# Expert shares travel with the rows and are applied per expert tile; the tail adds halves on GpSimd and transposes one pair ahead

### Which function is being tuned?

```python
logits = xn @ moe_gate_w + moe_gate_b
topw, topi = jax.lax.top_k(logits, K)                 # K = 2
topw = jax.nn.softmax(topw, axis=-1)
w_dense = jnp.sum(jax.nn.one_hot(topi, E, dtype=xn.dtype) * topw[..., None], axis=-2)
h = _gelu(jnp.einsum('bsd,edh->ebsh', xn, ew1) + eb1[:, None, None, :])
eo = jnp.einsum('ebsh,ehd->ebsd', h, ew2) + eb2[:, None, None, :]
moe_out = jnp.einsum('ebsd,bse->bsd', eo, w_dense)
for i in range(NROT):                                 # NROT = 3
    moe_out = moe_out @ expm(gens[i])
combined = jnp.concatenate([abel_out, moe_out], axis=-1)
gate = jax.nn.sigmoid(combined @ gc_w + gc_b)
mixed = abel_out * (1.0 - gate) + moe_out * gate
return residual + mixed
```

### What does the change do?

The softmax share of each of a row's two experts is worked out in the attention stage and sent with the row, in two unused columns. In the expert stage VectorE picks the share of each slot, ScalarE multiplies the expert's bias by it, and the eviction multiplies the product by it and adds that bias. The share buffer of a tile is written with the back index, so the back index of tile t+2 now comes after the eviction of tile t. In the tail GpSimd adds the two halves, and TensorE transposes pair j+1 before it multiplies pair j. The last dense gelu and its sums, and the extra column of R, are moved ahead of the last evictions.

```diff
 # GpSimd, tail
+            for j in range(PAIRS):
+                p = j % 2
+                pool.wait_ge(s_pair_ld[j], 32)
+                if j > 1:
+                    pool.wait_ge(s_m_tr, j - 1)
+                pool.tensor_tensor(moe[p][:, 0:2, :], G[:, 3 * j:3 * j + 2, 0:D], G[:, 3 * j:3 * j + 2, D:2 * D], ALU.add)
+                pool.tensor_tensor(moe[p][0:PROWS, 2, :], G[0:PROWS, 3 * j + 2, 0:D], G[0:PROWS, 3 * j + 2, D:2 * D],
+                                   ALU.add).then_inc(s_mix, 1)
...
 # TensorE, tail
+            turn_moe(0, 0)
             for j in range(PAIRS):
-                rotate(j, j % 2, j == 0)
+                if j < PAIRS - 1:
+                    turn_moe(j + 1, (j + 1) % 2)
+                rotate(j, j % 2)
...
 # ScalarE, attention
+            def shares(c, p):
+                act.wait_ge(s_gap_ready, c + 2)
+                act.activation(share[:, p, :], gap[:, p, :], ACT.Exp).then_inc(s_shares, 1)
...
 # ScalarE, expert stage
+            def bias(t, p):
+                e = act.value_load(exi[0:1, bass.ds(t, 1)], min_val=0, max_val=E - 1)
+                act.wait_ge(s_back_to, t + 1)
+                after(act, s_eo_ready, t - 1)
+                act.activation(eb2w[p][:], eb2[:, bass.ds(e, 1), :].rearrange("p a n -> p (a n)"), ACT.Copy,
+                               scale=wrow[p][:, 0:1]).then_inc(s_eb2w, 1)
...
                     t = 2 * i + (2 + p)
                     tokT_out(t + 2, p)
+                    bias(t, p)
                     gelu(t + 1, 1 - p)
...
 # VectorE, attention (find_slots)
+                dve.wait_ge(s_shares, c + 2)
+                step(dve.tensor_scalar(gap[:, p, :], share[:, p, :], 1.0, None, ALU.add))
+                step(dve.reciprocal(xrow[p][:, :, D + 3], gap[:, p, :]))
+                dve.scalar_tensor_tensor(out=xrow[p][:, :, D + 4], in0=share[:, p, :], scalar=-1.0,
+                                         in1=xrow[p][:, :, D + 3], op0=ALU.add, op1=ALU.mult)
...
 # VectorE, expert stage (where_back, then down_out)
                 dve.wait_ge(s_second, t + 1)
+                dve.scalar_tensor_tensor(out=wrow[p][:], in0=second[p][:], scalar=tok[p][:, D + 4:D + 5],
+                                         in1=tok[p][:, D + 3:D + 4], op0=ALU.mult, op1=ALU.add)
                 dve.tensor_tensor(backi[:, bass.ds(t, 1)], tok[p][:, D + p:D + p + 1], second[p][:],
                                   ALU.add).then_inc(s_back_to, 1)
...
-                e = dve.value_load(exi[0:1, bass.ds(t, 1)], min_val=0, max_val=E - 1)
+                dve.wait_ge(s_eb2w, t + 1)
                 dve.wait_ge(s_down_mm, t + 1)
                 after(dve, (s_back0, s_back1)[p], stored)
-                dve.tensor_tensor(eo[p], ps[:, 4 + p, 0:D], eb2[:, bass.ds(e, 1), :].rearrange("p a n -> p (a n)"),
-                                  ALU.add).then_inc(s_eo_ready, 1)
+                dve.scalar_tensor_tensor(out=eo[p], in0=ps[:, 4 + p, 0:D], scalar=wrow[p][:, 0:1], in1=eb2w[p][:],
+                                         op0=ALU.mult, op1=ALU.add).then_inc(s_eo_ready, 1)
...
                     t = 2 * i + (2 + p)
+                    down_out(t, p, 16 * i + 16)
                     where_back(t + 2, p, 16 * i + 48)
-                    down_out(t, p, 16 * i + 16)
...
 # VectorE, tail: the weighting is gone
-            mix(0, 0)
             for j in range(PAIRS):
                 p = j % 2
-                if j < PAIRS - 1:
-                    mix(j + 1, 1 - p)
```

More of the change, by code:

```diff
@@ L101, in early_fusion_program @@
         R = sb("R", [128, 2, RG])
-        AW = 33760
+        AW = 30736
         arena = sb("arena", [128, AW])
@@ L220, in early_fusion_program @@
         rowid = sb("rowid", [128, TILES])
-        gap, wt1, wt2, zab, zmo = (sb(n, [128, TILES]) for n in ("gap", "wt1", "wt2", "zab", "zmo"))
+        zab, zmo = (sb(n, [128, TILES]) for n in ("zab", "zmo"))
+        gap = sb("gap", [128, 2, 3])
+        share = sb("share", [128, 2, 3])
+        wrow = [sb(f"wrow{k}", [128, 1]) for k in range(2)]
+        eb2w = [sb(f"eb2w{k}", [128, D]) for k in range(2)]
         cnti = sb("cnti", [128, E], I32)
@@ L325, in early_fusion_program @@
         s_gap_ready = sem("gap_ready")
-        s_gates = sem("gates")
+        s_shares = sem("shares")
+        s_eb2w = sem("eb2w")
         s_sent0 = sem("sent0")
@@ L348, in early_fusion_program @@
         s_r_wide = sem("r_wide")
-        s_weights_ready = sem("weights_ready")
-        s_weighted = sem("weighted")
         s_mix = sem("mix")
@@ L981, in _, with turn_moe @@
             down(t + 1, 1, eb_)
-            def rotate(j, p, peeled):
-                mb = 2 + 3 * p
+            def turn_moe(j, p):
                 pe.wait_ge(s_mix, j + 1)
-                if not peeled:
+                if j:
                     pe.wait_ge(s_mT_cp, j)
@@ L995, in rotate @@
                 last.then_inc(s_m_tr, 1)
+            def rotate(j, p):
+                mb = 2 + 3 * p
                 pe.wait_ge(s_mT_cp, j + 1)
-                if isinstance(j, int):
-                    after(pe, s_mr_ev, j - 1)
-                else:
+                if j > 1:
                     pe.wait_ge(s_mr_ev, j - 1)
@@ L1112, in round_ @@
                 pg = (k - 1) % 4
+                if k == 1 and not first:
+                    shares(j - 2, par)
                 if not no_prev:
@@ L1158, in _ @@
                 y_out(q + gp, gp, (PAIRS - 1) % 2, 3)
+            shares(PAIRS - 2, 0)
             c = PAIRS - 1
@@ L1169, in _ @@
             copy(eb1T[:], ps[:, 7, 0:4 * E]).then_inc(s_eb1_cp, 1)
-            act.wait_ge(s_gap_ready, PAIRS)
-            act.activation(wt2[:], gap[:], ACT.Exp).then_inc(s_gates, 1)
+            shares(PAIRS - 1, 1)
             for g in range(3):
@@ L1201, in gelu @@
                 last.then_inc(s_gelu, 1)
+            def bias(t, p):
[4 more added lines that the diff above has]
+                               scale=wrow[p][:, 0:1]).then_inc(s_eb2w, 1)
             act.wait_ge(s_eb1_cp, 1)
             act.wait_ge(s_experts_ready, 2)
+            act.wait_ge(s_ld_eb2, 16)
             tokT_out(0, 0)
@@ L1207, in _ @@
             gelu(0, 0)
+            bias(0, 0)
             tokT_out(2, 0)
             gelu(1, 1)
+            bias(1, 1)
             tokT_out(3, 1)
@@ L1219, in _ @@
             t = SLOT_TILES - 2
-            gelu(t + 1, 1)
+            bias(t, 0)
             act.activation(pre_all[:, SLOT_TILES // 2 - 2:TILES, 0:D], pre_all[:, SLOT_TILES // 2 - 2:TILES, 0:D],
                            ACT.Gelu).then_inc(s_abel_done, 1)
+            gelu(t + 1, 1)
+            bias(t + 1, 1)
             act.preload_act_table_set("natural_log_exp_and_others")
@@ L1232, in gate @@
                 act.activation(zg[:, 3 * p:3 * p + 3], zg[:, 3 * p:3 * p + 3], ACT.Exp, scale=-1.0).then_inc(s_z_exp, 1)
[L1234 to L1246, removed]
             turned(0, 0)
-            for j in range(PAIRS - 2):
+            for j in range(PAIRS - 1):
                 turned(j + 1, (j + 1) % 2)
                 gate(j, j % 2)
-                weighted(j + 2, j % 2)
-            turned(PAIRS - 1, 1)
-            gate(PAIRS - 2, 0)
             gate(PAIRS - 1, 1)
@@ L1382, in pick_experts @@
                 step(last)
-                dve.tensor_tensor(gap[:, bass.ds(3 * c, 3)], best[:, :, 1], best[:, :, 0],
-                                  ALU.subtract).then_inc(s_gap_ready, 1)
+                dve.tensor_tensor(gap[:, p, :], best[:, :, 1], best[:, :, 0], ALU.subtract).then_inc(s_gap_ready, 1)
                 for u in range(3):
@@ L1405, in find_slots @@
                 dve.tensor_copy(slots[p][:], slotf[:]).then_inc(s_slots_ready, 1)
-            FIND_STEPS = 2
+            FIND_STEPS = 4
             first_rows = lambda t: h_all[0:ROWS[t % 3], t, :]
@@ L1496, in _ @@
             dve.memset(counts[:], 0.0)
+            dve.memset(gap[:], 0.0).then_inc(s_gap_ready, 1)
             step(dve.tensor_scalar(less[:], em8[:], float(E), ident[:, 0:1], ALU.add, ALU.mult))
@@ L1590, in _ @@
             dve.tensor_copy(EX[:, 1], ps[:, 6, :].rearrange("p (k n) -> p k n", k=2)).then_inc(s_rmul_ev, 1)
+            down_out(0, 0, 0)
             where_back(2, 0, 32)
-            dve.wait_ge(s_ld_eb2, 16)
-            down_out(0, 0, 0)
             dve.wait_ge(s_rmul, 2)
             dve.tensor_copy(R[:, :, 0:D], ps[:, 7, :].rearrange("p (k n) -> p k n", k=2)).then_inc(s_fin_ready, 1)
+            for k in range(2):
+                step(dve.tensor_tensor_reduce(ysum[:, 0, :], ps[:, 7, k * D:(k + 1) * D], gcw[:, D:2 * D], 1.0, 0.0,
+                                              ALU.mult, ALU.add, zmo[:, k:k + 1]))
+            dve.tensor_copy(R[:, :, D], zmo[:, 0:2]).then_inc(s_r_wide, 1)
+            down_out(1, 1, 0)
             where_back(3, 1, 32)
-            down_out(1, 1, 0)
             moebase = step.base + step.n
@@ L1608, in _ @@
             step.loop(moebase + 2 * (SLOT_TILES // 2 - 2))
```

(4 more changed lines are left out.)

### What does the profiler show before the change?

One profiled execution on the slowest core, in us unless ns is written; L12 is line 12 of the kernel. 1 busy time (PEld: TensorE's weight loads), 2 busy tenths in 40 slices (PEclk: granted clock), 3 DMA queues, 4 the chain that ended last, 5 costly groups with the idle time before them and its releaser, 6 DMA issues.

```text
span 691.6 us, 15594 instructions
## 1 busy us (share of the span) xinstructions
PE 597.2 (86%) x4988; PEld 470.3 (68%) x4994; DVE 371.4 (54%) x1039; ACT 296.8 (43%) x702; POOL 154.2 (22%) x171
## 2 busy tenths in 40 slices
PE   3688898888988888898998999999999999997575
PEld 2455665655656566565776777788999999996353
DVE  7647765694757659576656333222323323334386
ACT  1134655464544646455453311244444444443341
POOL 7400002024060411506041620012222222222000
PEclk9898999999999999999999999999999999999699
DMA  9849999001010000101000260036766667773932
GB/s 279 264 124 346 349 349 322 4 1 42 0 41 0 12 29 0 41 0 38 5 20 25 76 236 0 0 127 199 214 205 220 208 210 219 209 216 107 274 116 78
DMA packets 65773, 90.02 MB, mean 130 GB/s; under 512 B 5936, under 2 KB 46864, under 8 KB 65616
## 3 DMA queue, kind: packets, MB, share of 16 engines
q1 hardware_dynamic: 60368, 75.54, 35.8%
q0 software_dynamic: 5376, 14.11, 5.8%
HBM read 51.40 MB, written 38.22 MB: 130 GB/s over the span
## 4 chain that ended last, share of the span: by engine, by line
PE 41%; issue 25%; DVE 12%; POOL 9%; ACT 6%; DMA 3%; SPq 1%; DVEq 1%; POOLq 0%; ACTq 0%
PE ps L583 11%; PE ps L748 9%; POOL eod L573 7%; PE ps L666 3%; PE ps L696 3%; PE ps L624 3%; ACT arena L1017 3%; PE ps L701 3%; ACT arena L1057 2%; DMA arena<-in_patches 2%; DVE arena L1364 2%; POOL xrow L533 2%; PE ps L709 1%; POOL xrow L532 1%; PE ps L675 1%
## 5 line engine op out<-in xcount | busy, mean ns | idle before, releaser
L1017 ACT ACTIVATE arena<-ps 128x164 f32<-128x164 f32 (+4 forms) x320 | 146.7, 500 | 238.7 <-PE ps L666 66.1
L583 PE MATMUL ps<-arena 128*72 128x256 f32 (+5 forms) x264 | 77.0, 451 | 20.8 <-DMA arena<-in_patches 14.6
L942 PE MATMUL ps<-arena 128*128 128x128 f32 x768 | 93.8, 275 | 0.6 <-ACT arena L1017 0.6
L951 PE MATMUL ps<-arena 128*128 x384 | 91.0, 379 | 0.0
L942 PEld LDWEIGHTS ps<-arena 128*128 128x128 f32 x768 | 89.5, 192 | 0.9 <-ACT arena L1017 0.8
L573 POOL DMA_INDIRECT eod<-arena,backi x48 | 46.2, 963 | 188.0 <-DVE arena L1575 188.0
L1199 ACT ACTIVATE arena<-ps,eb1T 128x128 f32<-128x128 f32 x192 | 54.9, 368 | 70.3 <-PE ps L942 70.3
L583 PEld LDWEIGHTS ps<-arena 128*128 128x128 f32 (+1 forms) x264 | 49.2, 193 | 43.2 <-DMA arena<-in_patches 14.7
L748 PE MATMUL ps<-arena 128*128 128x256 f32 x304 | 69.9, 381 | 5.4 <-ACT arena L1017 4.9
L951 PEld LDWEIGHTS ps<-arena 128*128 128x128 f32 x384 | 69.1, 190 | 8.0
L1575 DVE TENSOR_TENSOR arena<-ps,arena 128x256 f32<-128x256 f32 x48 | 20.4, 425 | 99.4 <-PE ps L951 99.4
(11 more groups left out here) (194 smaller groups left out, 876.9 us busy)
## 6 DMA issues: line engine op xcount, KB each, us to landing
arena<-in_ew SPq DMA_DIRECT2D x56, 512.0 KB, 3.7
xg<-blank SPq DMA_DIRECT2D x21, 1088.0 KB, 12.9
arena<-xg SPq DMA_DIRECT2D x48, 136.0 KB, 2.9
arena<-eod SPq DMA_DIRECT2D x8, 512.0 KB
out<-arena SPq DMA_DIRECT2D x16, 128.0 KB
arena<-in_patches SPq DMA_DIRECT2D x1, 1296.0 KB
arena<-eod SPq DMA_DIRECT2D x8, 144.0 KB
arena<-in_eb SPq DMA_DIRECT2D x1, 1024.0 KB, 8.8
```

The costliest lines, as they stand in the source:

```text
L583: last = pe.matmul(o, a, b, start=(n == 0), stop=(n == len(pairs) - 1))
L942: last = pe.matmul(ps[:, 1 + p, m * 128:(m + 1) * 128], w1[p][:, k, m * 128:(m + 1) * 128], tokT[p][:, k, :], start=(k == 0), stop=(k == 1))
L951: last = pe.matmul(ps[:, 4 + p, 0:D], hidT[p][:, k, :], w, start=(k == 0), stop=(k == 3))
L1017: return act.activation(o, i_, ACT.Copy)
```

### How long did it take before?

| what | value |
|---|---|
| time of the profiled execution | 693.5 us |
| its span in the trace | 691.6 us |
| TensorE busy, share of the span | 597.2 us, 86% |
| VectorE busy | 371.4 us, 54% |
| ScalarE busy | 296.8 us, 43% |
| GpSimd busy | 154.2 us, 22% |
| GpSimd product of 128x768 f32 (L532), mean | 1543 ns |
| expert stage, first token work to last return issue | about 452 to 638 us |
| tail, first load of a pair to the end | 639.3 to 691.6 us |

### What did the forecast say?

TensorE was taken to set the expert stage's pace, until the change closes a longer loop through the token load. 692.6 + 14 (loop) + 1 (attention) - 6.5 (tail) gave about 701 us; predicted 700 us, range 689 to 712.

### What happened to the run time?

Change in run time: +0.8%.

The kernel after takes 698.72 us (median of 4 runs, 697.30 to 699.58), the kernel before 692.47 us (691.49 to 695.95): a ratio of 1.008, with a 95% interval of 1.0042 to 1.0118. It is slower, as forecast (700 us). In the experiments further down, ratios are to 16 more runs of the kernel before (684.38 to 696.14 us, median 692.83), with slow executions left out. The traced execution took 697.95 us, its span is 696.1 us against 691.6 us.

What follows compares the result with a forecast made beforehand.

Steps and rivals of the forecast that it cites:

- a new loop through the token load: Expert stage: back index behind the eviction closes a two-tile loop of 8.05 us against 7.48, 14 us more over 24 turns.
- ScalarE's new 0.51 us per tile: Expert stage: ScalarE's extra biased scale, about 0.4 us per tile, falls into a wait for TensorE and costs nothing.
- the way to the index: Expert-stage loop: from the transposes through eviction and share operation to the end of the back index, 5.3 us.
- the load was sized right: Expert-stage loop: the token load lands in 2.5 to 2.6 us, plus 0.2 us for the two hand-overs.
- The way to the other side: Expert stage: a token load landing within 1.9 us fits the loop into 7.48 us, giving 687 us; chance of faster 0.17.
- Loads land sooner than before: Expert stage: token loads take 2.5 to 2.6 us, from 2.6 to 3.3, as they follow the last weight load by more.
- The tail: Tail: transposing one pair ahead hides the copy, a pair falls from 4.60 to 3.7 us, gaining 6.5 us over seven pairs.
- The start, which was to come out even: Start of the tail: TensorE's wait for the second pair uses up what the shorter mixing saves.
- GpSimd's adds: Tail: GpSimd's additions of the halves take some 1.5 us and hide.
- the 1 us charged: Attention: VectorE's three small share operations add 0.7 us per pair, charged at 1 us in all.

### Why was the prediction right?

**The main cause: a new loop through the token load.** The prediction said that the back index of tile t+2 (the row to which each of its results goes back), moved behind the eviction of tile t, would hold back the load of token tile t+4, so that a loop of transposes, products, eviction, index and load over two tiles becomes longer than TensorE's own 7.48 us. That is what happens. With the shares kept and the index alone put ahead of the eviction again, the kernel took 688.61 us instead of 698.72 us, and the stretch from the first to the last token transposes fell from 185.3 us to 176.2 us (176.1 us before the change). With only the two calls exchanged in the kernel before, it took 700.39 us against 692.83 us, with a stretch of 185.8 us. The order is both needed and enough for the loss of 9.2 us: the stretch took 185.3 to 187.3 us in all four traced kernels with the late index, 176.1 and 176.2 us in both with the early one; the longer eviction (0.48 against 0.42 us) and ScalarE's new 0.51 us per tile cost nothing that can be seen, as TensorE was full with both in place.

**Its size was taken too large.** Forecast: a loop of 8.05 us, 14 us in all. Measured: 9.2 us over some 23 steps of two tiles, or 7.88 us each, against TensorE's 7.48. The terms, averaged over the 39 turns that the trace of the kernel after shows from 479 us on: the eviction starts 4.20 us behind the transposes (forecast 4.36), the index ends 0.87 us after that (0.94), the load is issued 0.23 us later and the next transposes start 2.63 us behind the issue (0.2 and 2.5 to 2.6). So the way to the index was taken 0.2 us too long, about what the loop was off by; the load was sized right, though it varies much: transposes start 2.17 to 3.39 us behind the issue. The way to the other side, a load that lands within 1.9 us, did not occur: the quickest took 2.1 us.

Loads land sooner than before, as the prediction supposed: a median of 2.4 us, against 3.0 us late in the expert stage of the kernel before. A load is now issued 2.42 to 2.88 us behind the weight load ahead of it, before 1.29 to 1.65 us. The two experiments on the order agree (with the index early again 1.28 to 1.65 us and a median of 3.0 us, with the calls exchanged 2.44 to 2.84 us and 2.6 us), so this is the likely reason, though no run isolates it.

The Trainium skill (DMA: Bandwidth & Descriptors, section "Anatomy of one DMA — SWDGE (gpsimd) path") gives a fixed cost of about 2.0 us for a transfer, plus its bytes at 436 GB/s; that is fitted to transfers issued by GpSimd, and for 136 KB it would give an estimate of 2.3 us. The trace of the kernel after agrees for these loads of SyncE, with 2.1 us at the least and 2.4 us in the middle; the 3.0 us before lie above it.

**The tail: right in kind, and in size within what one trace can tell.** Forecast was a gain of 6.5 us, because transposing one pair ahead hides the copy and takes a pair from 4.60 to 3.7 us. From the first pair load to the end, the tail took 52.3 us before and 44.8 us after, a gain of 7.5 us; two other kernels with the tail of after took 46.2 and 45.7 us, a gain of 6.1 and 6.6 us. TensorE's pair fell to 3.18 us, as transposes and products overlap by 0.16 us at either end (by the modelled ends of the trace), and VectorE's waits for stored output buffers kept the average at 3.3 us. That gives 8.7 us over seven pairs, more than forecast. The start, which was to come out even, lost 1.2 us: the first gate came 15.2 us after the first pair load, against 14.0 us before, because TensorE now transposes the second pair ahead of the first product; with that undone the gate came after 13.5 us. The sum is right in part because these two misses cancel. With turning ahead alone undone the tail took 49.7 us and a pair 4.25 us, so by that one run some 4.9 us come from turning ahead and 2.6 us from moving the weighting off VectorE and ScalarE. GpSimd's adds took some 2.0 us a pair (1.27 and 0.72), not the 1.5 us supposed, and stayed hidden.

**A cost that the prediction did not have: 0.9 us at the end of the expert stage.** The last sums of the dense branch were moved ahead of the last two evictions. The timeline of after:

```profile
643.41 3.63 PE L963 MATMUL ps<-arena 128*128 x16
...
645.66 0.68 DVE L1610 TENSOR_REDUCE zab<-ysum 128x2 f32<-128x512 f32 x1
646.38 0.24 DVE L1640 TENSOR_SCALAR zab<-zab,gcb 128x24 f32<-128x24 f32 x1
646.68 0.07 DVE L1641 MEMSET zg<- 128x8 f32 x1
646.76 0.88 DVE L1601 SCALAR_TENSOR_TENSOR arena<-ps,wrow,eb2w 128x256 f32<-128x256 f32 x2
647.52 0.96 POOL L576 DMA_INDIRECT eod<-arena,backi  x1 [3.92 <-DVE arena L1601]
648.78 0.96 POOL L576 DMA_INDIRECT eod<-arena,backi  x1 [0.31 <-issue]
```

Both evictions wait for the sums and come together, and GpSimd then issues the two returns one after the other. Before, the last return was issued 0.87 us after the last product (636.82 against 635.95); now it is 1.74 us (648.78 against 647.04). The first pair load follows the last return's issue by 2.48 us in both kernels, so the 0.87 us reach the tail whole. In all four kernels with the sums moved ahead, 13.3 to 13.4 us lie between the last token transposes and the first pair load, in both without 12.5 us.

**Attention: VectorE's three operations cost more than the 1 us charged.** Forecast was 0.7 us of added work per pair, of which 1 us in all would be felt. The expert stage starts 1.9 us later in the traced run. Each of the eight pairs has one product of 12 matmuls for its dense branch; here are the first, second and sixth pair's, in the timelines of before and of after:

```profile
116.42 4.60 PE L583 MATMUL ps<-arena 128*128 128x264 f32 x12 [0.90 <-ACT arena L1017]
...
156.99 4.60 PE L583 MATMUL ps<-arena 128*128 128x264 f32 x12 [0.90 <-ACT arena L1017]
...
320.43 2.92 PE L583 MATMUL ps<-arena 128*128 128x264 f32 x12 [0.90 <-ACT arena L1017]
```

```profile
116.78 2.92 PE L595 MATMUL ps<-arena 128*128 128x264 f32 x12 [0.90 <-ACT arena L1033]
...
155.96 4.60 PE L595 MATMUL ps<-arena 128*128 128x264 f32 x12 [0.90 <-ACT arena L1033]
...
320.64 4.58 PE L595 MATMUL ps<-arena 128*128 128x264 f32 x12 [0.90 <-ACT arena L1033]
```

TensorE's clock changes two of them, and the changes cancel: the first is 1.68 us shorter after, the sixth 1.66 us longer, and in either kernel five of the eight are long. Between the second and the sixth, where the four products that start are long in both, four pairs took 163.44 us before and 164.68 us after, 0.31 us more per pair. The kernel before with only the two calls exchanged took 163.39 us, so these spacings repeat well. With VectorE's three operations taken out of the kernel after, they took 163.02 us, 0.41 us less per pair. Without the clock, the stretch from the first to the eighth product is some 1.5 us longer after, nearly all of it before the sixth; the other 0.4 us of the 1.9 had come before the first product (116.78 against 116.42 us), where two kernels with one attention code differ by 1.1 us, and from the eighth product to the expert stage all took 64.6 to 64.7 us.

**The time is nearer than its terms.** The forecast terms add up to 8.5 us more than before (14 and 1, less 6.5), the traced stages to 4.5 us (9.2, 1.9 and 0.9, less 7.5), and the medians differ by 6.25 us; the stages were read from the traced runs alone. The loop was taken 4.8 us too large, and two costs that were too small or missing made up for part of it. That 700 us came within 1.3 us of the median is in part luck; that the kernel is slower, and why, is not.

### What carries over to other kernels?

With double buffers, follow what releases the buffer: any result that the next load of that buffer waits for is part of a loop with that load's landing time in it, and an operation moved behind an eviction can close it although no engine gets busier. Here one more column of buffer, and the index back at its place, took the same change from 698.72 to 688.61 us, from some 6 us above the kernel before to some 4 us below it. Before moving work ahead of the last evictions of a stage, look at what the next stage's first load waits for.

### What did the runs show of the hardware?

**VectorE beside GpSimd.** While GpSimd added halves, some of VectorE's operations took longer. The final multiply-adds of before and after, from the views of those lines (ns, least, median, most):

```profile
L1645 DVE SCALAR_TENSOR_TENSOR arena<-arena,zg,h_all x24: 471/480/485, 655.2 to 687.5; 128x256 f32<-128x256 f32 x16, 72x256 f32<-72x256 f32 x8
```

```profile
L1668 DVE SCALAR_TENSOR_TENSOR arena<-arena,zg,h_all x24: 470/478/695, 668.7 to 692.0; 128x256 f32<-128x256 f32 x16, 72x256 f32<-72x256 f32 x8
```

The first three pairs' multiply-adds each ran beside a GpSimd addition of halves and took 1.48 or 1.49 us for three; the last five pairs', after the last such addition had ended at 678.66 us, took 1.27 us, as before the change. A 128x3 addition of the gate took up to 0.91 us while GpSimd was adding, against 0.17 us at most before. The Trainium skill (SBUF — State Buffer, section "Who interferes with whom") says that a VectorE instruction with two inputs in SBUF contends with a GpSimd instruction that reads SBUF, for a read port that they share; the multiply-adds have two such inputs, and the trace agrees, with 695 against 485 ns at the most.

**The clock.** The granted clock of TensorE was 1.00 (2.4 GHz) through the sixth pair's dense product in the kernel before and 0.63 on average, part of the time at 1.2 GHz, in the kernel after; just ahead of it TensorE had been busy for 0.79 of 1.68 us before and for 0.79 of 1.70 us after, so that does not tell the two apart. The product took 4.46 to 4.60 us in all four kernels whose attention stage has ScalarE's share exponentials, and 2.92 us in both without. The first pair's took 4.60 us before and 2.92 us in the five other kernels, the second to fifth pair's 4.31 to 4.60 us in all six. No run isolates why. Five of eight long products, each some 1.7 us above 2.92 us, cost the kernel before some 8.4 us, an estimate from these rows, and more than the whole change. That they lie on the path is seen where the first pair's fell from 4.60 to 2.92 us with only the two calls exchanged: the second pair's product followed 38.86 us later instead of 40.57.
